# Feature attention with its projections issued earlier, and the Hadamard weights' transform moved inside a self-attention stage

## The diff under test

The block of `hadamard_weights` is gone. Its loads are issued behind those of the self-attention of layer L2, its matmuls run on TensorE after the fourth query/key projection, ScalarE copies the results out (4 copies of 512 columns, now with the scale 1/32), and TensorE waits for these copies before the first scores. The three levels run on GpSimd instead of VectorE, one operation after each `normalize` from the third unit on, and a single multiplication of 2,048 columns replaces eight scalar ones. In feature attention each projection is issued one sequence earlier, the two rounding operations become one, the affine step on `dots` moves from VectorE to ScalarE, `distances` of the next sequence goes ahead of `attend`, and the output bias is added for one sequence at a time.

```diff
 def self_attention(..., beside=None):        # beside: HadamardWeights, in L2_attn alone
 ...
+            if beside:
+                beside.loads(sp)
         layer_norm(k, loads)
 ...
                 project_qk(2)
                 project_qk(3)
+                if beside:
+                    beside.transform(pe)
                 pe.wait_ge(sem["wv"], 16)
                 pe.wait_ge(sem["proj_qk"], 2)
                 project_v(0)
                 project_v(1)
+                if beside:
+                    beside.freed(pe)
                 scores(0)
 ...
                 for m in range(4):
                     keep_qk(m)
+                if beside:
+                    beside.keep(act)
                 exponentials(0)
 ...
                     if u + AHEAD < UNITS:
                         stage(u + AHEAD)
                     normalize(u)
+                    if beside and u >= 2:
+                        beside.level(pool, u - 2)

-def hadamard_weights(k, name, down):          # a block of its own
 ...
+class HadamardWeights:
 ...
+    def loads(self, sp):                      # 1 MB of weights, h128, su
 ...
+    def transform(self, pe):
+        pe.wait_ge(self.s["loaded"], 48)
+        for m in range(FFN_TILES):
+            ins = pe.matmul(self.k.banks[:, m // 2, (m % 2) * D:(m % 2 + 1) * D], self.h128[:, :], self.wd[:, m, :],
+                            start=True, stop=True)
+            if m % 2:
+                ins.then_inc(self.s["turned"], 1)
+
+    def freed(self, pe):
+        pe.wait_ge(self.s["copied"], 4)
+
+    def keep(self, act):
+        for n in range(4):
+            act.wait_ge(self.s["turned"], n + 1)
+            act.activation(self.z[0][:, 2 * n:2 * n + 2, :].rearrange("p m d -> p (m d)"), self.k.banks[:, n, :], ACT.Copy,
+                           scale=1.0 / 32).then_inc(self.s["copied"], 1)
+
+    def level(self, pool, n):
+        s, z = self.s, self.z
+        if n == 0:
+            pool.wait_ge(s["copied"], 4)
+        if 1 <= n <= 6:
+            pool.wait_ge(s["step"], n)
+        if n < 6:
+            level = n // 2
+            src, dst = (t[:, :, :].rearrange("p (a two b) d -> p a two (b d)", two=2, b=1 << level)
+                        for t in (z[level % 2], z[(level + 1) % 2]))
+            pool.tensor_tensor(dst[:, :, n % 2], src[:, :, 0], src[:, :, 1], ALU.subtract if n % 2 else ALU.add)\
+                .then_inc(s["step"], 1)
+        elif n == 6:
+            pool.tensor_tensor(z[0][:, :, :], z[1][:, :, :], self.su[:, :].unsqueeze(2).broadcast_to((P, FFN_TILES, D)),
+                               ALU.mult).then_inc(s["step"], 1)
+
+    def store(self, sp):                      # in the block of self_attention
+        sp.wait_ge(self.s["step"], 7)
 ...

 def feature_attention(k, name):
 ...
                 project(0)
+                project(1)
                 for b in range(B):
-                    if b + 1 < B:
-                        project(b + 1)
+                    if b + 2 < B:
+                        project(b + 2)
                     turn(b)
                     angles(b)
 ...
+                def similarities(b):          # ScalarE
+                    act.wait_ge(s["distance"], b + 1)
+                    act.activation(dots[:, b % 2], dots[:, b % 2], ACT.Copy, scale=-2.0 / 8, bias=FE / 8)\
+                       .then_inc(s["dotted"], 1)
 ...
+                waves(0)
                 for b in range(B + 3):
                     if b < B:
-                        waves(b)
+                        similarities(b)
+                    if b + 1 < B:
+                        waves(b + 1)
                     if b >= 3:
                         copy_back(b - 3)
 ...
                 for b in range(B):            # GpSimd
                     rotate(b)
-                pool.tensor_tensor(k.x[:, :, :], k.x[:, :, :], bo[:, :].unsqueeze(1).broadcast_to((S, B, D)), ALU.add)\
-                    .then_inc(s["added_bias"], 1)
+                differences(0)
                 for b in range(B):
-                    differences(b)
+                    if b + 1 < B:
+                        differences(b + 1)
+                    add_bias(b)
 ...
-                    dve.tensor_scalar(rnd[:, at], ph[:, at], MAGIC, None, ALU.add).then_inc(s["rounded"], 1)
-                    dve.wait_ge(s["rounded"], 2 * n + 1)
-                    dve.tensor_scalar(rnd[:, at], rnd[:, at], MAGIC, None, ALU.subtract).then_inc(s["rounded"], 1)
+                    dve.tensor_scalar(rnd[:, at], ph[:, at], MAGIC, MAGIC, ALU.add, ALU.subtract).then_inc(s["rounded"], 1)
 ...
+                def distances(b):             # VectorE
+                    dve.wait_ge(s["sine_squared"], b + 1)
+                    if b >= 2:
+                        dve.wait_ge(s["weighted"], b - 1)
+                    dve.tensor_reduce(dots[:, b % 2].rearrange("s h g -> s (h g)"), wave[:, b % 2], X, ALU.add)\
+                       .then_inc(s["distance"], 1)
+
                 def attend(b):
-                    dve.wait_ge(s["sine_squared"], b + 1)
-                    dve.tensor_reduce(dots[:, :, :].rearrange("s h g -> s (h g)"), wave[:, b % 2], X, ALU.add)\
-                       .then_inc(s["distance"], 1)
-                    dve.wait_ge(s["distance"], b + 1)
-                    dve.tensor_scalar(dots[:, :, :], dots[:, :, :], -2.0 / 8, FE / 8, ALU.mult, ALU.add).then_inc(s["dotted"], 1)
                     dve.wait_ge(s["dotted"], b + 1)
 ...
-                dve.wait_ge(s["added_bias"], 1)
+                distances(0)
                 for b in range(B + 3):
+                    if b + 1 < B:
+                        distances(b + 1)
                     if b < B:
                         attend(b)
```

More of the change, by code:

```diff
@@ L175, with self_attention @@
 AHEAD = 3
-def self_attention(k, name, src, chunks, rows, scale, bias):
+def self_attention(k, name, src, chunks, rows, scale, bias, beside=None):
     nc, a = k.nc, k.a
@@ L222, in loads, with _ @@
                     sp.dma_start(dst[:, :], a[f"{name}_{nm}"].partition_broadcast(S)).then_inc(sem["bias"], 16)
+            if beside:
+                beside.loads(sp)
         layer_norm(k, loads)
         with nc.Block() as block:
+            @block.sync
+            def _(sp):
+                if beside:
+                    beside.store(sp)
             @block.tensor
@@ L1723 @@
 FFN_TILES = 8
-def hadamard_weights(k, name, down):
[L1730 to L1769, removed]
@@ new lines, with __init__, sb @@
+class HadamardWeights:
+    def __init__(self, k, ctx, name, down):
+        def sb(nm, shape):
+            return ctx.enter_context(k.nc.sbuf_tensor(f"{name}_{nm}", shape, F32))
+        self.k, self.name, self.down = k, name, down
+        self.wd = sb("wd", [P, FFN_TILES, D])
+        self.z = [sb(f"z{j}", [P, FFN_TILES, D]) for j in range(2)]
+        self.h128, self.su = sb("h128", [P, P]), sb("su", [P, FFN_TILES])
+        self.s = k.sems("hadamard", ("loaded", "turned", "copied", "step", "stored"))
+    def loads(self, sp):
+        a, s = self.k.a, self.s
+        sp.dma_start(self.wd[:, :, :], a[f"{self.name}_wd"]).then_inc(s["loaded"], 16)
+        sp.dma_start(self.h128[:, :], a["h256"][0:P, 0:P]).then_inc(s["loaded"], 16)
+        sp.dma_start(self.su[:, :], a[f"{self.name}_su_dp"]).then_inc(s["loaded"], 16)
+    def transform(self, pe):
[29 more added lines that the diff above has]
+        sp.wait_ge(self.s["step"], 7)
+        sp.dma_start(self.down.rearrange("m p d -> p m d"), self.z[0][:, :, :]).then_inc(self.s["stored"], 16)
+        sp.wait_ge(self.s["stored"], 16)
@@ L1852, in feature_attention @@
         apart, wave = sb("apart", [S, 2, H * HKV, FE]), sb("wave", [S, 2, H * HKV, FE])
-        dots, m2 = sb("dots", [S, H, HKV]), sb("m2", [S, H * HD, HKV])
+        dots, m2 = sb("dots", [S, 2, H, HKV]), sb("m2", [S, H * HD, HKV])
         o = sb("o", [S, 2, H, HD])
@@ L2012, in differences, with add_bias @@
                         .then_inc(s["apart"], 1)
+                def add_bias(b):
+                    pool.tensor_tensor(k.x[:, b, :], k.x[:, b, :], bo[:, :], ALU.add).then_inc(s["added_bias"], 1)
                 for b in range(B):
                     rotate(b)
-                pool.tensor_tensor(k.x[:, :, :], k.x[:, :, :], bo[:, :].unsqueeze(1).broadcast_to((S, B, D)), ALU.add)\
-                    .then_inc(s["added_bias"], 1)
+                differences(0)
                 for b in range(B):
-                    differences(b)
+                    if b + 1 < B:
+                        differences(b + 1)
+                    add_bias(b)
             @block.vector
@@ L2049, in phases @@
                     dve.wait_ge(s["phased"], last)
-                    dve.tensor_scalar(rnd[:, at], ph[:, at], MAGIC, None, ALU.add).then_inc(s["rounded"], 1)
-                    dve.wait_ge(s["rounded"], 2 * n + 1)
-                    dve.tensor_scalar(rnd[:, at], rnd[:, at], MAGIC, None, ALU.subtract).then_inc(s["rounded"], 1)
```

(27 more changed lines are left out.)

## What the kernel has to compute

```python
# L2_ffn (n = 256 hidden, 1024 inner)
x = fwht(x * SU_ug) / SCALE
x_up   = x @ W_up.T   * (Wscale_ug[:INTER] * SCALE)
x_gate = x @ W_gate.T * (Wscale_ug[INTER:] * SCALE)
x = silu(x_gate) * x_up
x = fwht(x * SU_dp) / SCALE
x = x @ W_down.T * (Wscale_dp * SCALE)

# L3_attn (16 query heads, 8 key/value heads of 16)
def softmax_kernel(x, R):                       # R: 8 random directions
    x = x / maximum(norm(x), 1e-6)
    p = einsum('...d,ed->...e', x, R)
    return concatenate([sin(p), cos(p)]) / sqrt(F)
q, k, v = x @ Wq.T + bq, x @ Wk.T + bk, x @ Wv.T + bv      # q, k: rope; k, v: repeated to 16 heads
qp, kp = softmax_kernel(q, R), softmax_kernel(k, R)
kv  = einsum('bhsf,bhsd->bsfd', kp, v)          # a sum over heads, at each token
out = einsum('bhsf,bsfd->bhsd', qp, kv).reshape(b, s, 256)
x = x + out @ Wo.T + bo
```

## Baseline

| | |
|---|---|
| time, median of 3 runs | 2818.75 us (2810.31 to 2819.74) |
| profiled execution, its own time | 2815.14 us |
| span in its profile | 2812.6 us, 39,069 instructions |
| mean granted TensorE clock | 0.907 of full speed |
| busy: TensorE | 2386.6 us (85%) |
| busy: VectorE | 1734.2 us (62%) |
| busy: GpSimd | 1392.6 us (50%) |
| busy: ScalarE | 1108.1 us (39%) |
| stretch 1745 to 1830 us (self-attention of L2), 85 us | TensorE busy 74.90, VectorE 61.26, ScalarE 38.92, GpSimd 41.01 |
| stretch 2382 to 2409 us (transform of the weights), 27 us | TensorE 5.20, VectorE 10.40, ScalarE 3.16, GpSimd 0 |
| stretch 2499 to 2541 us (feature attention, first pass), 42 us | TensorE 25.17, VectorE 23.16, ScalarE 8.33, GpSimd 23.90 |
| stretch 2541 to 2612 us (feature attention, second pass), 71 us | TensorE 20.82, VectorE 60.54, ScalarE 19.51, GpSimd 24.62 |

### Profiler output for the unedited kernel

How to read it: one execution, slowest core, us unless ns; L and a number is a source line. 1 busy time by engine, 2 the same in 40 slices (tenths; PEclk the granted TensorE clock), 3 DMA queues, 4 the chain that set the end, 5 groups by cost and what they waited for, 6 DMA issues and landing times. The chain is left out here.

```text
span 2812.6 us, 39069 instructions
## 1 busy us (share of the span) xinstructions
PE 2386.6 (85%) x13510; PEld 1201.8 (43%) x13510; DVE 1734.2 (62%) x2665; ACT 1108.1 (39%) x1890; POOL 1392.6 (50%) x774
## 2 busy tenths in 40 slices
PE   2787999996998989799998698989799997672778
PEld 2453344443555556244443354555244443331444
DVE  5656666643666767666662565867666661559565
ACT  2345444442444433244443343433244443333343
POOL 4340799893000554398888000554498986024320
PEclk9967999997999989799999699989799998785779
DMA  2011000001221011000000121021000000201011
GB/s 67 16 52 55 1 1 1 1 1 33 65 61 51 4 55 53 1 1 1 1 1 1 50 62 42 1 68 40 1 1 1 1 1 17 59 22 21 16 33 47
DMA packets 70390, 70.73 MB, mean 25 GB/s; under 512 B 34134, under 2 KB 51634, under 8 KB 69782
## 3 DMA queue, kind: packets, MB, share of 16 engines
q1 hardware_dynamic: 70238, 68.73, 8.6%
HBM read 65.86 MB, written 2.69 MB: 24 GB/s over the span
## 5 line engine op out<-in xcount | busy, mean ns | idle before, releaser
L1151 POOL TENSOR_TENSOR L_xattn_total_w<-L_xattn_total_w,L_xattn_pr 128x800 f32<-128x800 f32 x432 | 812.7, 1881 | 98.8 <-ACT L_xattn_pr L1278 38.9
L1306 DVE TENSOR_REDUCE L_xattn_top<-banks 128x2 f32<-128x964 f32 (+1 forms) x420 | 477.3, 1136 | 356.3 <-PE banks L1164 351.6
L1278 ACT ACTIVATE L_xattn_pr<-banks 128x800 f32<-128x800 f32 x528 | 416.5, 835 | 584.0 <-PE banks L1200 583.8
L1211 PE MATMUL banks<-L_xattn_pr,kv_tok 128*64 128x400 f32 x2112 | 417.5, 513 | 0.0
L1197 PE MATMUL banks<-L_xattn_q_hh,kv_hl 128*128 128x400 f16 x1152 | 295.1, 338 | 0.0
L1200 PE MATMUL banks<-L_xattn_q_l,kv_h 128*128 128x400 f16 x1152 | 291.6, 335 | 0.0
L401 POOL MEMSET L_attn_v<- 100x4096 f32 x3 | 10.5, 3516 | 494.8 <-POOLq L120 285.4
L1164 PE MATMUL banks<-kv_hl,L_xattn_q_hh 64*128 64x482 f16 x498 | 197.6, 414 | 48.5 <-DVE L_xattn_top L1300 20.5
L1561 PE MATMUL banks<-L_ffn_src_h,L_ffn_gu_h 128*128 128x400 f16 x584 | 198.0, 339 | 14.5 <-DVE L_ffn_src_l L1710 14.4
L1329 DVE RECIPROCAL banks<-banks 128x100 f32<-128x100 f32 x192 | 134.8, 752 | 108.3 <-PE banks L1224 108.3
L1211 PEld LDWEIGHTS banks<-L_xattn_pr,kv_tok 128*64 128x64 f32 x2112 | 126.1, 136 | 167.6 <-issue 113.8
(11 more groups left out here) (265 smaller groups left out, 4360.1 us busy)
## 6 DMA issues: line engine op xcount, KB each, us to landing
L_ffn_gu<-in_L_ffn_gu SPq DMA_DIRECT2D x73, 256.0 KB, 2.6
L_xattn_raw<-in_L_xattn_raw SPq DMA_DIRECT2D x32, 384.0 KB, 3.0
L_ffn_dn<-in_L_ffn_dn SPq DMA_DIRECT2D x65, 128.0 KB, 2.0
L_xattn_raw<-in_L_xattn_raw SPq DMA_DIRECT2D x16, 288.0 KB, 2.7
L_xattn_rkr<-in_L_xattn_rkr SPq DMA_DIRECT2D x48, 64.0 KB, 3.0
ctx_raw<-in_ctx SPq DMA_DIRECT2D x8, 352.0 KB
L_xattn_kct<-in_L_xattn_kct SPq DMA_DIRECT2D x16, 96.0 KB, 2.7
L_attn_wo<-in_L_attn_wo SPq DMA_DIRECT2D x4, 256.0 KB, 4.2
```

The costliest lines, as they stand in the source:

```text
L1151: ins = pool.tensor_tensor(to, to, weights_of(u), ALU.add)
L1211: ins = pe.matmul(k.banks[DL * c:DL * (c + 1), 4, 0:NT], k.kv_tok[:, b, t, :], weights[:, c * NT:(c + 1) * NT], start=t == 0, stop=t == LT ...
L1278: act.activation(weights_of(u)[0:m, :].rearrange("p (c n) -> p c n", c=2), k.banks[0:m, bank:bank + 2, 0:NT], ACT.Exp).then_inc(sem["exped ...
L1306: dve.tensor_reduce(top3[:, 2 * p:2 * p + n], k.banks[:, 6:6 + n, 0:TOP], X, ALU.max)\
```

## Expected

Stages run one after another, so a saving counts if it shortens a block's last chain. Block −26.3, products +3.5, GpSimd's work +11 and feature attention −12 sum to −23.8 us: 2795 us, range 2782 to 2809.

## On the chip

The edit saved 0.81% of the run time.

The changed kernel takes 2790.63 us (median of 8 runs, 2786.81 to 2804.09); the kernel before takes 2817.12 us (median of 8, 2809.70 to 2819.82). The ratio is 0.9919, with a 95% interval of 0.9899 to 0.9939, so 17 to 28 us are gone.

A forecast was written before the change was run, and what follows sets the result against it.

The forecast's parts named there:

- The block's 26.3 us: Between cross attention's end and the next normalization: the transform's standalone block goes, 26.3 us saved, about 0.6 us of block change stays.
- The products, +3.5 us: L2 self-attention, TensorE: eight products take about 3.6 us where the engine is hardly idle and scores wait; +3.5 us.
- GpSimd's work, forecast at +11 us: L2 self-attention: about 18 us of added GpSimd operations in seven successive units, partly absorbed by idle time and lead; +11 us.
- 5 us of idle time: L2 self-attention: GpSimd was idle only some 0.7 us in each of seven units, 5 us in all, to absorb added work.
- some 2 us of lead: L2 self-attention: the three units in flight give about 2 us more room for GpSimd's added work.
- Feature attention, forecast at −12 us: Feature attention: earlier angles 5 us, the 192-column operation 3, the second rounding 2, shorter second-pass rounds 2; 12 us gained.
- the last angles: Feature attention: angles waited 1.24 us per round behind a later projection; about 0.5 must stay, so 5 us over seven rounds.
- The operation of 192 columns: Feature attention: 3.31 us beside GpSimd's output bias addition; with that moved it should take about 0.3, saving 3 us.
- The rounding: Feature attention: the second rounding, 2.79 us, disappears, partly behind GpSimd's differences; 2 us saved.
- The second pass: Feature attention: shorter rounds of the second pass give 2 us more.
- The way to the other side: GpSimd delays VectorE some 2.4 us in each of seven self-attention units; bias collisions eat feature attention's 12 us; 2824 us.

## Looking back

### Why the prediction was right, and which of its terms were off

The forecast was 2795 us, 23.8 less, as a sum of four terms: a block that goes, the products and GpSimd's work that come back in the self-attention, and a gain in feature attention. The sum held: in the touched stages the trace shows 22.9 us less, and the ratio of the times, 0.9919, makes 22.8. In part that is luck: a term that the forecast put at nothing (+3.2 us, below) was for the most part made up for by sizes that were off the other way.

**Main cause.** The Hadamard transform of the weights doesn't depend on the activations, and in its own block it cost 26.2 us in which hardly anything else ran. Moved into a self-attention stage it costs 16.8 us there, so the move gains 9.4. Feature attention, made 13.25 us shorter, is the larger part of the result, above all because each projection is issued one sequence earlier: with that order alone put back, its stage took 120.95 us instead of 113.94. With the move alone the kernel took 0.9969 of the time before, with feature attention alone 0.9961.

**The block's 26.3 us** were forecast from the gap between the end of the cross attention and the next normalization, less 0.6 us for the change of blocks. Measured: the gap fell from 26.93 to 0.62 us, and the stage by 26.21. A block that stands alone is the easiest thing to price: its price is the gap. (The stage without the block took 554.9 to 557.9 us in six kernels whose code there is the same, so one profile gives it to some 3 us.)

**The products, +3.5 us**, were scaled from a row of four products of 256 columns in the same place. Measured: 3.45, with all of GpSimd's share of the transform taken away.

**GpSimd's work, forecast at +11 us, came to 13.35**, and this is the term that was mis-sized. The forecast took 18 us of added work, 5 us of idle time and some 2 us of lead that the three units in flight give. The work was right (six levels of 2.36 us and one multiplication of 3.60 make 17.8) and so was its mechanism: with the levels and the multiplication left out, the stage fell from 104.48 to 91.13 us, and the waits of TensorE's score products for staged keys vanished. What the sum lacked is the clock: it put the price of a waiting TensorE at nothing beyond the wait. Right after TensorE had waited 2.39 us behind the longest operation, it ran for some 7 us at the lower of its two levels (1.2 GHz): the granted clock is 0.60 over the 8.6 us that hold this stretch, and eight transposes took 1.54 us instead of 0.89. By the rows at 1.00 these matmuls take 3.9 us, so the clock cost about 3.2. With the multiplication cut in two the longest such wait was 1.15 us, the clock stayed at 1.00 and the stage took 100.56 us, 3.92 less.

The rest of this term was nearly right. Up to the first normalization behind the added work, GpSimd runs 11.8 us later than with that work left out, so 17.8 us met 6.0 us of room instead of 5; behind that, about 1.6 us are caught up instead of 2 (an estimate: the stage's 13.35 less 11.8 and 3.2). Without the clock the term would have been about 10.2 us. How long the slow stretch lasts changes from run to run: with the same code in this stage two other runs took 104.35 and 102.90 us.

**Feature attention, forecast at −12 us, came to −13.25.** Measured from the stage's start, the last angles start 6.3 us earlier (forecast 5): the projection no longer stands between the transposed queries' copy and the next angles, and a sequence takes 3.25 us instead of 3.99 in five rounds. That makes 3.7; the last two rounds, with no projection left to run, give 3.0 together, and the first angles come 0.4 later. With only the order of the projections put back, the stage got 7.0 us longer. The other parts are read from the two traces and weren't put back singly. The operation of 192 columns on the norms, which had stood beside GpSimd's bias addition for 3.31 us, takes 0.26 (forecast 3, measured 3.05). The rounding gave only 1.2 of the 2 us forecast: the subtraction behind it, 1.36 us before, took 3.38 beside GpSimd's differences. The second pass gave 2.7 instead of 2: 4.7 from its first multiplication to its last and 0.1 behind that, less 2.1 ahead of the first, where VectorE now takes two sums and waits 2.41 us for the second squares.

**The way to the other side** was that GpSimd's long operations would hold up VectorE in the self-attention as the bias addition had done. They didn't. VectorE's maximum and its subtraction there take 0.99 us each in the midst of GpSimd's levels, as long as before. First two lines of the kernel before, then two of the changed one:

```profile
1761.64 0.99 DVE L428 TENSOR_REDUCE L_attn_top<-banks 100x8 f32<-100x800 f32 x1 [0.71 <-PE banks L257]
1762.67 0.99 DVE L432 TENSOR_TENSOR L_attn_sc<-banks,L_attn_top 100x800 f32<-100x800 f32 x1
...
1799.51 0.99 DVE L443 TENSOR_REDUCE L_attn_top<-banks 100x8 f32<-100x800 f32 x1 [1.18 <-PE banks L264]
1800.54 0.99 DVE L447 TENSOR_TENSOR L_attn_sc<-banks,L_attn_top 100x800 f32<-100x800 f32 x1
```

The maximum reads its operand from PSUM (`banks`), the subtraction one of its two. The subtraction in feature attention, with both inputs in SBUF, did get longer. The Trainium skill, in "SBUF — State Buffer", section "Who interferes with whom", says that an operation of VectorE with two inputs in SBUF contends with a GpSimd operation that reads SBUF, that one with at most one such input, outside the modes that use two ports, doesn't, and that a `tensor_reduce` never does on this chip. By that rule the levels can't touch these two operations of VectorE in the self-attention, and the trace agrees (0.99 and 0.99 us); the 3.38 us are its other side. The operation of 192 columns (3.31 us beside the bias addition, 0.26 without) has only one input in SBUF; the same section names `tensor_scalar` among the operations that can enter a two-port mode, which would fit, but no run here shows the mode. What the new bias additions lost in feature attention (2.77 us for one that takes 0.72 elsewhere) fell on GpSimd while VectorE went on, so it took little from the gain.

### What to carry to other kernels

Work moved beside other work costs what exceeds the idle time of its engine at that very place: the same three operations, 2.4 us each, cost nothing in 8 us of idle time ahead of the first unit and 1.5 us each inside the units, where the engine had 0.7 us to spare. And one 2.39 us wait of TensorE cost some 1.6 to 3.2 us more, through the clock, in each of the four kernels that had it. So before moving work, list the idle time of the engine that will take it, unit by unit, and put the work where the long gaps are, in pieces short enough that TensorE, waiting for the engine, isn't starved for long. For an order of issue, look for the loop that a neighbour's work closes: one projection issued earlier took 0.74 us out of each of five rounds without removing any work.

### What the runs showed of the hardware that was not expected

TensorE's granted clock fell in the middle of a stage: for 58 us (1752 to 1810) it was 1.00, with no wait over 1.51 us, then came one wait of 2.39 us, and over the next 8.6 us the granted clock was 0.60. In all four kernels with that wait slow transposes follow it, for 3.8 to 7.1 us; with the long operation cut in two the same stretch ran at 1.00. GpSimd's multiplication by one factor per 256 columns (2,048 columns in 3.60 us, 1,024 in 1.90) was faster than its sum of two full operands (1,024 columns in 2.36 us).
